# A ternary attention product moved from a stage of its own into the main software pipeline

**Profiler page.** The page is one execution under the profiler, slowest core; times in us unless marked ns, Lnnn a source line. Parts: engine busy times, 40 slices in busy tenths (PEclk is TensorE's granted clock), DMA queues, the critical chain, the costliest instruction groups (busy, mean ns, idle before and its releaser), DMA issues.

```text
span 715.0 us, 11748 instructions
## 1 busy us (share of the span) xinstructions
PE 522.6 (73%) x3642; PEld 445.4 (62%) x3643; DVE 419.7 (59%) x985; ACT 308.5 (43%) x690; POOL 157.1 (22%) x171
## 2 busy tenths in 40 slices
PE   5933335535988887977977977978764199999995
PEld 1422224524777776776776776777653188999994
DVE  3479979965467778778778778766553611111110
ACT  2644672013355555556546546445421134444440
POOL 1010000001003303313213213213221224444442
PEclk9975555555599999999999999999865589999998
DMA  8300000069200000000000000000000812200000
GB/s 219 107 1 0 0 0 0 0 245 428 121 1 1 1 14 1 13 13 0 13 13 0 13 8 5 13 5 11 14 13 14 293 53 75 58 26 3 0 0 0
DMA packets 8006, 32.05 MB, mean 45 GB/s; under 512 B 2747, under 2 KB 5361, under 8 KB 6766
## 3 DMA queue, kind: packets, MB, share of 16 engines
q1 hardware_dynamic: 4846, 27.62, 10.9%
q0 software_dynamic: 3136, 4.13, 2.1%
HBM read 31.14 MB, written 5.68 MB: 52 GB/s over the span
## 4 chain that ended last, share of the span: by engine, by line
PE 37%; DVE 24%; issue 20%; POOL 9%; ACT 3%; DMA 3%; DVEq 1%; POOLq 0%; SPq 0%; ACTq 0%
PE bank L734 7%; PE bank L718 5%; POOL small L1373 4%; PE bank L723 3%; PE bank L508 3%; POOL heads_mem L1409 3%; POOL heads_mem L1403 3%; DVE var L1228 2%; PE bank L591 2%; PE bank L532 2%; PE bank L451 2%; DMA w_mem<-rows_dram,slot_i 2%; PE bank L644 2%; DVE mean L1221 2%; ACT big L751 1%
## 5 line engine op out<-in xcount | busy, mean ns | idle before, releaser
L751 ACT ACTIVATE big<-bank 96x250 f32<-96x250 f32 (+8 forms) x223 | 106.4, 515 | 177.0 <-PE bank L542 46.8
L1373 POOL TENSOR_TENSOR small<-small,cst 125x1 f32<-125x1 f32 (+1 forms) x52 | 31.9, 614 | 336.1 <-DVE small L1129 166.4
L532 PEld LDWEIGHTS bank<-big,w_mem 96*128 96x128 f32 x624 | 76.6, 203 | 2.7 <-ACT big L751 1.3
L532 PE MATMUL bank<-big,w_mem 96*128 96x125 f32 x624 | 76.8, 287 | 1.0 <-ACT big L751 1.0
L1360 DVE SCALAR_TENSOR_TENSOR w_mem<-bank,w_mem 128x192 f32<-128x192 f32 x28 | 11.7, 418 | 105.0 <-PE bank L734 105.0
L734 PE MATMUL bank<-big,w_mem 128*128 x336 | 61.8, 335 | 0.0
L920 ACT ACTIVATE big<-bank,nmax 125x125 f32<-125x125 f32 x156 | 41.2, 397 | 37.8 <-DVE nmax L1202 37.8
L953 ACT ACTIVATE w_mem<-bank 128x384 f32<-128x384 f32 x56 | 24.4, 488 | 74.3 <-PE bank L723 74.2
L734 PEld LDWEIGHTS bank<-big,w_mem 128*128 128x128 f32 x336 | 53.9, 190 | 3.3
L1427 POOL DMA_INDIRECT w_mem<-rows_dram,slot_i x28 | 28.8, 1030 | 76.9 <-DVE w_mem L1360 64.8
L591 PE MATMUL bank<-big 125*125 125x65 f32 x312 | 38.7, 284 | 9.1 <-ACT big L751 9.1
(11 more groups left out here) (247 smaller groups left out, 1037.6 us busy)
## 6 DMA issues: line engine op xcount, KB each, us to landing
big<-in_experts SPq DMA_DIRECT2D x8, 2304.0 KB, 15.9
rows_dram<-row SPq DMA_DIRECT2D x13, 219.7 KB
w_mem<-in_w_qkv SPq DMA_DIRECT2D x1, 1728.0 KB, 14.7
big<-in_w_in SPq DMA_DIRECT2D x1, 768.0 KB, 7.7
big<-in_frames SPq DMA_DIRECT2D x4, 156.2 KB
cst<-in_consts SPq DMA_DIRECT2D x1, 597.5 KB, 5.1
wo<-in_w_out SPq DMA_DIRECT2D x1, 576.0 KB, 15.3
w_mem<-rows_dram,slot_i POOLq DMA_INDIRECT x28, 2.1
```

The source lines that it names most:

```text
L532: mm = pe.matmul(bank[5 + j // 4][:, (j % 4) * ROWS:(j % 4 + 1) * ROWS], w1[:, c, j * 128:(j + 1) * 128], x2T[:, c, :], start=(c == 0), st ...
L751: return act.activation(out_, in_, ACT.Copy)
L1373: g.tensor_tensor(small[0:ROWS, a + n:a + 2 * n], small[0:ROWS, a:a + n], C("minus_half", ROWS)[:, 0:n], ALU.pow)\
```

**Starting point.**

| what | value |
|---|---|
| median of 3 runs | 718.76 us (717.87 to 729.66) |
| profiled execution | 717.03 us, span 715.0 us |
| PE (TensorE) busy | 522.6 us (73%) |
| DVE (VectorE) busy | 419.7 us (59%) |
| ACT (ScalarE) busy | 308.5 us (43%) |
| POOL (GpSimd) busy | 157.1 us (22%) |
| last chain by engine | PE 37%, DVE 24%, issue 20%, POOL 9%, ACT 3%, DMA 3% |
| experts' load | 8 x 2304.0 KB, 15.9 us to landing (median) |

**Task.**

```python
def _absmean_quant(x):
    s = jnp.mean(jnp.abs(x)) + EPS
    u = x / s
    return jnp.round(jnp.clip(u, -1.0, 1.0)), s      # straight-through form left out

def _L0_attn_ref(x, w_qkv):
    ...
    attn = jnp.einsum('bhnd,bhmd->bhnm', q_q, k_q) * scale
    attn = attn * q_s * k_s
    attn_q, qk_s = _absmean_quant(attn)
    out = jnp.einsum('bhnm,bhmd->bhnd', attn_q, v_q)
    out = out.transpose(0, 2, 1, 3).reshape(B, N, C)
    return out * qk_s * v_s

    h = _L0_tok_ref(x, ...)                                    # mel features, 192 wide
    h = h + _L0_attn_ref(_layernorm(h, axis=-1), L0_attn_w_qkv)
    h = h + _L0_ffn_ref(_layernorm(h, axis=-1), ...)           # ternary gated FFN, 512 hidden
    h = h + _L1_attn_ref(_layernorm(h, axis=-1), ...)          # 12 heads of 64, softmax, head variance gate
    h = h + _L1_ffn_ref(_layernorm(h, axis=-1), ...)           # 16 experts, one per token
```

**Patch.** The separate stage is gone. `thresholds`, `pv0` and `add_attn0` become stages of the main pipeline, at lags 0, 1 and 1; every other stage's lag grows by 1. A tile's 12 heads are handled at once. Instead of two compares, the scores are multiplied by a unit that makes the threshold 0.5, 192 is added so that the write to bf16 rounds to whole numbers, and the result is clamped to 191..193; TensorE takes the 192 off again with one more matmul (`minus16`). The order of the stages within a step changes on all engines: silu ahead of the variance on VectorE, the row's scaling ahead of the squares on ScalarE, the rsqrt of y ahead of `scale_squares` on GpSimd, `scores1` ahead of `yq_turn` on TensorE. The first layer's weight rounding moves into ScalarE's earlier pipeline, two memsets move to GpSimd. Six pairs of experts are loaded two at a time, behind the stores of rows 8, 9 and 10.

```diff
--- before.py
+++ after.py
@@ -42,6 +42,7 @@
 ROUND = 12582912.0
+SHIFT = 192
 AUG = MELS + 1
...
@@ -203,8 +205,8 @@
         v16 = take(NT * DIM, BF16, ROWS).rearrange("p (t n) -> p t n", t=NT)
-        signs = [take(WIDE // 2, BF16, ROWS) for _ in range(2)]
-        below = [take(WIDE // 2, BF16, ROWS) for _ in range(2)]
+        signs = take(WIDE, BF16, ROWS)
+        shifted = take(WIDE, BF16, ROWS)
         melT_sb = take(MELS, rows=2 * BINS)
...
@@ -316,6 +319,8 @@
+        pv0_bank = bank[2][0:ROWS, 256:256 + DIM]
+
         block = ctx.enter_context(nc.Block())
...
@@ -367,17 +372,16 @@
-            sp.wait_ge(sem("pv0_mm"), 2 * NT)
-            for pair in range(6):
-                sp.dma_start(big[:, pair * PAIR:(pair + 1) * PAIR], experts[pair, :, :])\
-                    .then_inc(sem("in_experts"), 16)
-
-            def store_row(t):
+            for t in range(NT):
                 sp.wait_ge(sem("row_ready"), t + 1)
-                sp.dma_start(rows_dram[bass.ds(t * ROWS, ROWS), :], row[:, :])\
+                sp.dma_start(rows_dram[t * ROWS:(t + 1) * ROWS, :], row[:, :])\
                     .then_inc(sem("row_stored"), 16)
-
-            pipeline(sp, [(store_row, 0)], NT)
+                if 8 <= t < 11:
+
+                    sp.wait_ge(sem("pv0_mm"), NT)
+                    for pair in (2 * (t - 8), 2 * (t - 8) + 1):
+                        sp.dma_start(big[:, pair * PAIR:(pair + 1) * PAIR], experts[pair, :, :])\
+                            .then_inc(sem("in_experts"), 16)
...
@@ -497,23 +501,18 @@
-            def pv0(half):
-                def stage(t):
-                    pe.wait_ge(sem("signs"), 2 * t + half + 1)
-                    at_least(pe, sem("h1"), 2 * t - 1 + half)
-                    v = tile_of(v16, t)
-                    for n in range(6):
-                        head = 4 * (n % 3) + n // 3 + 2 * half
-                        o = bank[6 * half][0:ROWS, head * D0:(head + 1) * D0]
-                        mm = pe.matmul(o, signs[half][:, n * ROWS:(n + 1) * ROWS],
-                                       v[:, head * D0:(head + 1) * D0], start=True, stop=True)
-                    mm.then_inc(sem("pv0_mm"), 1)
-                return stage
-
-            pipeline(pe, [(pv0(0), 0), (pv0(1), 0)], NT)
-
-
-            pe.wait_ge(sem("h1"), 2 * NT)
+            def pv0(t):
+                pe.wait_ge(sem("signs"), t + 1)
+                at_least(pe, sem("h1"), t)
+                at_least(pe, sem("h3"), t - 4)
+                v = tile_of(v16, t)
+                pe.matmul(pv0_bank, minus16[:, :], v, start=True, stop=False)
+                for n in range(HEADS):
+                    head = 4 * (n % 3) + n // 3
+                    mm = pe.matmul(pv0_bank[:, head * D0:(head + 1) * D0], signs[:, n * ROWS:(n + 1) * ROWS],
+                                   v[:, head * D0:(head + 1) * D0], start=False, stop=(n == HEADS - 1))
+                mm.then_inc(sem("pv0_mm"), 1)
+
             pe.wait_ge(sem("in_attn1"), 48)
@@ -577,6 +576,7 @@
                 at_least(pe, sem("h3"), t)
+                at_least(pe, sem("h1"), capped(t + 5))
                 for c in range(6):
@@ -664,10 +664,10 @@
-            pipeline(pe, [(x2_turn, 2), (ffn_in, 1), (qk1, 2), (normed_turn, 5),
-                          (probs_turn, 3), (router_mm, 5), (yq_turn, 1), (scores1, 2),
-                          (gated_turn, 4), (ffn_out, 1), (pv1, 3), (project1, 4), (v1, 2),
-                          (xq_turn, 0)], NT)
+            pipeline(pe, [(x2_turn, 3), (ffn_in, 2), (qk1, 3), (normed_turn, 6),
+                          (probs_turn, 4), (router_mm, 6), (pv0, 1), (scores1, 3), (yq_turn, 2),
+                          (gated_turn, 5), (ffn_out, 2), (pv1, 4), (project1, 5), (v1, 3),
+                          (xq_turn, 1)], NT)
@@ -808,15 +808,20 @@
-            pipeline(act, [(qkT0_copy, 0), (abs_sum, 2)], NT)
-
-
-            act.wait_ge(sem("ffn_scales"), 1)
-            for n, (w, w16, scale) in enumerate(((win_raw, win16, R_W[0:KC, 0:1]),
-                                                 (wout_raw, wout16, R_W[:, 1:2]))):
-                act.activation(w, w, ACT.Copy, scale=scale, bias=ROUND).then_inc(sem("w_rounded"), 1)
-                act.wait_ge(sem("w_rounded"), n + 1)
-                act.activation(w16[:, :, :], w, ACT.Copy, bias=-ROUND).then_inc(sem("w_whole"), 1)
+            def round_ffn(t):
+
+                if not isinstance(t, int) or t > 1:
+                    return
+                for n, (w, w16, scale) in enumerate(((win_raw, win16, R_W[0:KC, 0:1]),
+                                                     (wout_raw, wout16, R_W[:, 1:2]))):
+                    if t == 0:
+                        act.wait_ge(sem("ffn_scales"), 1)
+                        act.activation(w, w, ACT.Copy, scale=scale, bias=ROUND).then_inc(sem("w_rounded"), 1)
+                    else:
+                        act.wait_ge(sem("w_rounded"), n + 1)
+                        act.activation(w16[:, :, :], w, ACT.Copy, bias=-ROUND).then_inc(sem("w_whole"), 1)
+
+            pipeline(act, [(qkT0_copy, 0), (round_ffn, 0), (abs_sum, 2)], NT)
@@ -924,10 +929,10 @@
             act.preload_act_table_set("natural_log_exp_and_others")
-            pipeline(act, [(x2T_copy, 2), (dev_square, 4), (gate_sigmoid, 1), (log_var, 4),
-                          (y_square, 1), (qkT1_copy, 2), (scale_row, 5), (nT_copy, 5),
-                          (probsT_copy, 3), (yqT_copy, 1), (outT_copy, 4), (router_exp, 5),
-                          (softmax_exp, 2), (vx_copy, 2), (xqT_copy, 0)], NT)
+            pipeline(act, [(x2T_copy, 3), (gate_sigmoid, 2), (scale_row, 6), (dev_square, 5),
+                          (y_square, 2), (qkT1_copy, 3), (nT_copy, 6), (log_var, 5),
+                          (probsT_copy, 4), (yqT_copy, 2), (outT_copy, 5), (router_exp, 6),
+                          (softmax_exp, 3), (vx_copy, 3), (xqT_copy, 1)], NT)
@@ -965,6 +970,7 @@
             v.tensor_copy(other16[:, :], C("other", ROWS)).then_inc(sem("ident16"), 1)
+            v.memset(minus16[:, :], -float(SHIFT)).then_inc(sem("ident16"), 1)
             v.memset(qk_pad, 0.0).then_inc(sem("pads"), 1)
@@ -1084,38 +1090,30 @@
             link2(v.scalar_tensor_tensor(T_HI, S_A, 0.5, IGAIN, ALU.mult, ALU.mult))
-            link2(v.tensor_scalar(T_LO, T_HI, -1.0, None, ALU.mult))
+            link2(v.tensor_scalar(upto, C("lane"), T_HI, None, ALU.is_le))
+            link2(v.tensor_reduce(A_UNIT, upto, AX.X, ALU.add))
+            link2(v.tensor_scalar(A_UNIT, A_UNIT, 2.0, -1.0, ALU.mult, ALU.add))
+            link2(v.reciprocal(A_UNIT, A_UNIT))
             link2(v.tensor_tensor(FAC0, S_A, S_QKV[:, 2:3], ALU.mult))
-            def thresholds(half):
-                def stage(t):
-                    at_least(v, sem("pv0_mm"), 2 * t - 1 + half)
-                    s = tile_of(scores0, t)[:, half * WIDE // 2:(half + 1) * WIDE // 2]
-                    v.tensor_scalar(below[half], s, T_LO[0:ROWS, :], None, ALU.is_lt)\
-                        .then_inc(sem("below"), 1)
-                    v.wait_ge(sem("below"), 2 * t + half + 1)
-                    v.scalar_tensor_tensor(signs[half], s, T_HI[0:ROWS, :], below[half], ALU.is_gt,
-                                           ALU.subtract).then_inc(sem("signs"), 1)
-                return stage
-
-            def add_attn0(half):
-                def stage(t):
-                    v.wait_ge(sem("pv0_mm"), 2 * t + half + 1)
-                    heads = lambda a: a.rearrange("p (b n) -> p b n", b=3)[:, :, 32 * half:32 * half + 32]
-                    v.scalar_tensor_tensor(heads(tile_of(h, t)), heads(bank[6 * half][0:ROWS, 0:DIM]),
-                                           FAC0[0:ROWS, :], heads(tile_of(h, t)),
-                                           ALU.mult, ALU.add).then_inc(sem("h1"), 1)
-                return stage
-
-            pipeline(v, [(thresholds(0), 0), (add_attn0(0), 1), (thresholds(1), 0),
-                         (add_attn0(1), 1)], NT)
-
+            def thresholds(t):
+                at_least(v, sem("pv0_mm"), t)
+                at_least(v, sem("signs"), t)
+                v.tensor_scalar(shifted, tile_of(scores0, t), A_UNIT[0:ROWS, :], float(SHIFT),
+                                ALU.mult, ALU.add).then_inc(sem("shifted"), 1)
+                v.wait_ge(sem("shifted"), t + 1)
+                v.tensor_scalar(signs, shifted, SHIFT + 1.0, SHIFT - 1.0, ALU.min, ALU.max)\
+                    .then_inc(sem("signs"), 1)
+
+            def add_attn0(t):
+                v.wait_ge(sem("pv0_mm"), t + 1)
+                v.scalar_tensor_tensor(tile_of(h, t), pv0_bank, FAC0[0:ROWS, :], tile_of(h, t),
+                                       ALU.mult, ALU.add).then_inc(sem("h1"), 1)
...
                     .then_inc(sem("win_ternary"), 1)
-            v.memset(vx[:, :, D1:D1 + 1], 1.0).then_inc(sem("vx_ones"), 1)
...
@@ -1280,12 +1278,11 @@
```

(27 more changed lines are left out.)

**Estimate beforehand.** VectorE was taken to bound both the separate stage and the pipeline's steps. The sum was 718.8 - 42.5 (stage) + 12 (longer steps) + 3 (first step, scalar chain, fill) = 691 us, range 680 to 706 us.

**Effect.**

| | before | after |
|---|---|---|
| median | 718.35 us | 676.64 us |
| profiled execution's span | 715.0 us | 674.2 us |
| PE busy | 522.6 us | 511.2 us |
| DVE busy | 419.7 us | 397.2 us |
| mean granted clock | 0.83 | 0.858 |

One of the four executions of each kernel ran 1.6% slower at a lower clock; the medians include it, the ratio does not.

What follows compares the result with a forecast made beforehand.

Steps and rivals of the forecast that it cites:

- The stage goes, 42.5 us: First layer's separate ternary product stretch, 106.86 to 149.33 us: deleted, its work moving into the pipeline behind; 42.5 us less.
- VectorE sets the step: Main pipeline step of 27.30 us: VectorE runs in order through it and bounds it, 21.02 us busy.
- The product's VectorE work, 2.2 us: Per tile in the pipeline: two tensor_scalar passes of about 0.80 us, one add of about 0.45 us, issue gaps; 2.2 us.
- The step, 28.2 us, 0.9 more than before, or 12 us over 13 tiles: Main pipeline step with the product in it: 28.2 us, 0.9 us more than before, 12 us over 13 tiles.
- the order's term: Main pipeline step: the new order gives back some of the product's added time, about 1 us of it at GpSimd's scale.
- GpSimd's collision goes, worth 1 us: VectorE's product of 512, 1.86 us beside GpSimd's scale against 0.69: that scale falls later, about 1 us goes.
- Silu may wait up to 1 us for the sigmoid: VectorE in each step: silu, now ahead of the variance, meets the sigmoid sooner and may wait up to 1 us.
- TensorE has room for the product's matmuls, 1.3 to 1.8 us: TensorE in each step, busy 22.26 of 27.30 us: 13 more matmuls of some 1.3 to 1.8 us fit.
- TensorE's 3.3 us wait goes, because the row's scaling comes early: TensorE's 3.30 us wait for the scaled row goes with earlier scaling, pays for the product's matmuls, brings the scores earlier.
- First step and longer fill, 3 us: Start of the main pipeline: the additional short first step, the scalar chain and a longer fill cost 3 us.
- The loads are hidden: Expert loads behind the stores of rows 8 to 10: hidden, a step being longer than two loads' 4.6 MB take.

**Why the kernel became faster, and faster than predicted.**

The main cause is that the separate stage's 42.5 us are gone and that the steps of the main pipeline took the product in without becoming longer: the first eight intervals behind the fill, which hold it, lasted 26.8 us in the mean against 27.1 us. Half of these steps ran at full clock and took 26.3 us, the other half at 0.94 and took 27.6 us; before, the steps took 27.3 us at 0.94. The product itself costs a step 1.4 us; the new order of work within a step and the clock give it back.

The new order takes idle waits out of VectorE. In the kernel before, with its stage kept, the new order alone made the step 24.9 us at full clock in place of 27.3 us at 0.94, and the kernel 709.2 us. At one and the same clock of 0.94 the order is worth less: with the product in it a step took 28.7 us in the old order and 27.6 us in the new, 1.1 us less.

Its larger weight, once the product is in the pipeline, is TensorE's clock. The product moved with the old order took 733.4 us, more than the 718 us of the kernel before. In six of its eight full steps behind the first, TensorE's granted clock was 0.66 to 0.70, and those steps took 34 to 35 us, as VectorE waited up to 5 us for the router's exponential behind the slow matmuls; its one step at full clock took 27.1 us. Moved with the new order the kernel took 676.6 us, with every full step at 0.94 or 1.00. By the two full-clock steps, 27.1 and 26.3 us, some 7 us of the 57 us between the two kernels (nine steps of 0.8 us) are VectorE's waits, an estimate; most of the rest is the clock. The two parts of the change don't add: -9.6 us for the order, +14.6 us for the rest, -42 us for both.

That a wait of TensorE can bring the clock down is shown: one wait of about 2 us, put alone into the finished change ahead of the transposes of the scaled row, made it 720.5 us. That the wait for this row (3.3 us in the kernel before, up to 3.7 us with the old order, none in the change) is what held the clock down is shown in part: scaling the row early in the old order brought 733.4 us down to 705.3 us, and part of the wait moved behind the transpose.

- *The stage goes, 42.5 us.* Right.
- *VectorE sets the step.* Right at equal clock. With the old compares over all 1500 scores in the change, 1.2 us more VectorE work a tile (2.39 against 1.16 us), the step at a clock of 0.94 took 28.8 us against 27.6 us. The kernel took 701.9 us: 16 of its 25 us more are this work, the rest is lower clock.
- *The product's VectorE work, 2.2 us.* Too large: two passes over 1500 bf16 took 0.61 and 0.55 us (forecast 0.8 each) and the add 0.42 us, 1.58 us together. The pass times had been doubled from one over half as many elements, whose 0.41 us did not double. The new order's own steps went from 24.9 us without the product to 26.3 us with it, so 1.4 us was the price.
- *The step, 28.2 us, 0.9 more than before, or 12 us over 13 tiles.* This is the step that failed: it came out at 26.8 us in the mean, 0.3 us shorter than before and not 0.9 us longer. The forecast took 27.3 us, added 2.2 us for the product and left about 1.3 us to come back from the new order. At the same clock of 0.94, as far as one step of the old order shows, it was 27.3 us before, 28.7 us with the product in the old order and 27.6 us in the new: +1.4 and -1.1 us. So the order's term had about the right size, from the wrong waits: the 1 us was expected from GpSimd, and what went were VectorE's waits for y's reciprocal root (0.74 us), for the router's exponential (1.27 us) and for the heads' product (0.43 us), part of the 6.3 us of idle time in a step that the forecast passed over as short waits and gaps. The product's term was 0.8 us too large. And the clock stood in the sum at nothing: half of the steps now ran at 1.00 in place of 0.94, and such a step took 1.3 us less (26.3 against 27.6 us). Over the stretch in which the pipeline is full and drains, with eight tiles' products in it, 0.9 us a tile would have added 7 us; it took 303.0 us against 308.5 us, 5.5 us less: 2.7 us in the eight steps with a new product, 2.3 us in the one behind them, which ran at full clock, and 0.5 us in the last three.
- *GpSimd's collision goes, worth 1 us.* Wrong: it moved. The product of 512 beside GpSimd's scaling of the squares fell from 1.86 us to 0.7 to 1.1 us, but the scaling of y (a tensor_scalar of 512) went from 0.49 to 1.65 us, since GpSimd's scaling of the squares now runs beside that. The Trainium skill, "SBUF — State Buffer", section "Who interferes with whom", calls the ports that the two engines share an exclusive lock and says that issue order decides who blocks; both traces agree: GpSimd's instruction had started 0.50 us before VectorE's in the one and 0.43 us in the other, and VectorE's took 1.2 us more than its like each time.
- *Silu may wait up to 1 us for the sigmoid.* About right: at full clock its wait was 0.16 us, at 0.94 it was 1.1 us and 0.66 us in two places.
- *TensorE has room for the product's matmuls, 1.3 to 1.8 us.* Right: they took 1.2 us at full clock, and TensorE was busy 22.25 of 26.3 us.
- *TensorE's 3.3 us wait goes, because the row's scaling comes early.* The wait went, but not for this reason alone: with the scaling late again in the new order the wait was 1.17 us, the full steps stayed at 26.3 us, and the kernel took 682.0 us, with one step of 38.5 us at a clock of 0.64. And the gain was named as room for the matmuls. Its real weight is the clock. The wait of about 2 us put alone into the finished change, at the same place, left the step at 26.1 us while the clock was full, then brought the clock to 0.70 in five steps of 34 us, 720.5 us in all. The Trainium skill, "TensorE: Matmul & The Clock Gate", section "What's actually happening", says that the default is the throttled state and activity releases it; the run agrees in that the fall to 1.2 GHz came behind the idle stretch of 2.08 us, though the first such wait, 2.10 us, brought none.
- *First step and longer fill, 3 us.* The size came out: up to the first `gate_heads` the pipeline grew by 7.7 us, and this stretch holds the products of five tiles, for which the forecast has 5 x 0.9 = 4.5 us beside the 3 us. The mechanism is another, and the agreement may be luck. TensorE ran at half clock up to 162 us of the trace, and VectorE stood 4.15 us for the third tile's product, which waited behind 10.45 us of other matmuls. The new order alone, with no product in the pipeline, lengthened it by 2.4 us, and the product with the old order by 6.2 us.
- *The loads are hidden.* Right: moved alone they gave 716.8 against 717.5 us.

Most of the 14 us between the forecast's 691 us and the measured 676.6 us is thus the steps: 5.5 us less where 7 us more were forecast.

What stays open: which stretches of idle time bring the fall. The kernel before waited 3.3 us in each step and kept 0.94, while the added wait of about 2 us left one step at 1.00 and two at 0.94 before it brought 0.70. The change has a stretch of 1.9 us in each step ahead of the values' matmuls, and there the clock fell in some steps only and came back within them (0.94, 1.3 us a step). The new order without the product fell to 0.77 in two steps with no single wait of TensorE above 1 us in the step in front.

**What to carry to other kernels.**

Work taken from a stage of its own into a software pipeline cost here what it added to the step's limiting engine (1.4 us a tile in place of 3.3), where the order of the step left no new hole in TensorE. So read a change of order twice: once for the waits of the limiting engine, and once for the longest idle stretch of TensorE in a step and the granted clock behind it. When one part of a change is tried alone and is slower, look at the clock before dropping it: its partner may be what it lacks. And when two orders are compared by stretches of a trace, take a landmark that stands at the same place of the step in both.

**What the runs showed of the hardware that was not expected.**

- One wait of TensorE of about 2.1 us in each 26 us step, with the engine busy 22 us of it, left one step at full clock and two at 0.94; then half clock for about 20 us followed it in five steps in a row (0.70 granted, 34.0 to 34.1 us a step, with the wait at 2.1 us in the first and 1.7 us in the others). The 20 us are worked out from the granted clock.
- With half clock in some 20 us of it, a step bound by VectorE lasted 34.1 us in place of 26.1 us, while VectorE's busy time in it hardly changed (22.3 against 22.1 us). With the old order it lasted 35.1 us in place of 27.1 us.
- GpSimd's multiplication of 768 elements (1.8 us) made VectorE's tensor_tensor of 512 take 1.86 us in place of 0.69 us, and its tensor_scalar of 512 take 1.65 us in place of 0.49 us. Reordering moved the collision from the one to the other.
- A tensor_scalar over 1500 bf16 took 0.55 to 0.61 us, where one over 750 took 0.41 us.
